# Token staging and transposes of the second half placed beside the first half's last FFN and LN chain, without the barrier between the halves

### What does this kernel compute?

```python
# x: (8, 4096, 1024) float32
x = x + attn_a(layernorm(x))     # one head of width 1024, causal; scores / sqrt(1024); w_o
x = x + ffn(layernorm(x))        # 1024 -> 64; relu(s*W1+b1), 16 inner units each, . W2 + b2; 64 -> 1024
x = x + attn_b(layernorm(x))     # 16 heads of 64, causal; inside: LN(x + heads @ Wo) * gamma + beta
x = x + ffn(layernorm(x))        # the same FFN weights
```

### What was edited?

The barrier is taken out, and each user waits for what it needs. Staging has 12 slots instead of 4, in SBUF that chunk 15's projections set free; its first 12 loads are issued during chunk 15's attention. The second half's tiles are laid out anew, with K, Q and V of each ring slot apart. The items of chunk 15's FFN and LN are merged with the transposes of blocks 0 to 22; ScalarE evicts all of these. Blocks 23 to 29 come behind them, then projections of pair 0, and blocks 30 and 31 among these. K and Q of a pair are projected by halves of the sequence. The ones beside V in ring slots 2 and 3 are written later (`bones`).

```diff
 # plan_a: attention of chunk c
         plan.append(("S", c, 1))
+        if c == NQA - 1:
+            for b in range(STG):
+                plan.append(("bload", b))
         fill.run(reserve)
...
-    emit(f_pieces(NQA - 1))
+    return f_pieces(NQA - 1)
...
+STG = 12
...
+def kq_pieces(which, p, lo, hi):
+    return [sliced(8, 0.22, "kq", which, p, n) for n in range(lo, hi)]
 
 def proj_pieces(p):
     v = [sliced(4, 0.46, "bv", p, b) for b in range(8)]
-    out = k_pieces("k", p) + k_pieces("q", p) + v[:1] + [one(0.1, "bound", p)] + v[1:3]
+    out = []
+    for g in range(2):
+        for which in "kq":
+            out += kq_pieces(which, p, 4 * g, 4 * g + 4) + [one(0.4, "bnorm", which, p, g)]
+    out += v[:1] + [one(0.1, "bound", p)] + v[1:3]
...
-def plan_b(plan):
+def plan_b(plan, last):
     put = plan.append
 
-    def bt_pieces(n):
-        return ([one(0.0, "bload", n, t) for t in range(4)]
-                + [sliced(4, 0.21, "btr", n, t) for t in range(4)])
+    def btr(b):
+        out = [sliced(4, 0.26, "btr", b)]
+        if b + STG < 30:
+            out.append(one(0.0, "bload", b + STG))
+        return out
+
+    def blocks(lo, hi):
+        return [z for b in range(lo, hi) for z in btr(b)]
 
     put(("bconsts",))
     put(("wbload", 0))
     put(("wbload", 1))
-    first = []
-    for n in range(NQ2):
-        first += bt_pieces(n)
-    Filler(plan, first + proj_pieces(0)).rest()
+    v = [sliced(4, 0.46, "bv", 0, b) for b in range(8)]
+    pp = proj_pieces(0)
+    at = next(n for n, z in enumerate(pp) if z[1][0][0] == ("kq", "k", 0, 7, 0))
+    at_v = next(n for n, z in enumerate(pp) if z[1][0][0] == ("bv", 0, 0, 0))
+    first = (last[:3] + blocks(0, 13) + last[3:4] + blocks(13, 14) + last[4:5] + blocks(14, 15)
+             + last[5:10] + blocks(15, 21) + last[10:11] + blocks(21, 22) + last[11:13]
+             + blocks(22, 23) + last[13:] + blocks(23, 30)
+             + [one(0.0, "bload", 30), one(0.0, "bload", 31)]
+             + pp[:at] + v[:4] + blocks(30, 32) + pp[at:at_v] + v[4:5] + [one(0.1, "bound", 0)]
+             + v[5:7] + [one(0.0, "brst", 0)] + v[7:] + [one(0.0, "bneg", 0),
+             one(0.0, "wbload", 2), one(0.0, "bones")])
+    Filler(plan, first).rest()
...
 # on_scalar
     if kind == "btr":
-        return a[1] % 2 == 1
+        return a[0] < 23 or a[0] % 2 == 1
...
 # sync_program
         elif kind == "wbload":
             p = a[0]
+            q.wait_ge(P.wb_cast, 16 * 32)
+            q.wait_ge(P.p_av, step_a(NQA, 0))
...
         elif kind == "bload":
-            n, t = a
-            if n >= 1:
-                b, use = tb.bank["btr", n - 1, t]
+            blk, k = a[0], a[0] % STG
+            for old in (("v", NQA - 1, 1, 1), ("q", NQA - 1, 7)):
+                b, use = tb.bank[old]
                 q.wait_ge(P.f_mm[b], use)
...
+            lout = ("Lout", blk // 2, blk % 2)
+            q.wait_ge(P.ln_stored[tb.slot[lout][0]], 16 * tb.lout_count[lout])
+            if blk >= STG:
+                b, use = tb.bank["btr", blk - STG]
+                q.wait_ge(P.f_mm[b], use)
+            e.dma_start(out=M.bt_in[:, k, :], in_=dr["b_scr"][blk * 128:(blk + 1) * 128, :]
+                        ).then_inc(P.bt_in[k], 16)
...
-def barrier(q, tb, P):
...
 # build_nc: the barrier item between plan_a and plan_b goes
```

More of the change, by code:

```diff
@@ L201, in first_query @@
     return 128 * j if 0 <= j else 0
-def k_pieces(which, p):
-    out = []
-    for n in range(NQ2):
[L207 to L210, removed]
+def kq_pieces(which, p, lo, hi):
+    return [sliced(8, 0.22, "kq", which, p, n) for n in range(lo, hi)]
 def proj_pieces(p):
     v = [sliced(4, 0.46, "bv", p, b) for b in range(8)]
-    out = k_pieces("k", p) + k_pieces("q", p) + v[:1] + [one(0.1, "bound", p)] + v[1:3]
+    out = []
[3 more added lines that the diff above has]
+    out += v[:1] + [one(0.1, "bound", p)] + v[1:3]
     out += [one(0.0, "brst", p)] + v[3:4] + [one(0.0, "bneg", p)] + v[4:]
@@ L681, in sync_program @@
                 P.ln_stored[s], 16)
-        elif kind == "barrier":
-            barrier(q, tb, P)
         elif kind == "wbload":
             p = a[0]
+            q.wait_ge(P.wb_cast, 16 * 32)
+            q.wait_ge(P.p_av, step_a(NQA, 0))
             if p >= 2:
@@ L693, in sync_program @@
         elif kind == "bload":
-            n, t = a
-            if n >= 1:
-                b, use = tb.bank["btr", n - 1, t]
+            blk, k = a[0], a[0] % STG
+            for old in (("v", NQA - 1, 1, 1), ("q", NQA - 1, 7)):
+                b, use = tb.bank[old]
                 q.wait_ge(P.f_mm[b], use)
-            r0 = n * 512 + t * 128
-            e.dma_start(out=M.bt_in[:, t, :], in_=dr["b_scr"][r0:r0 + 128, :]).then_inc(
-                P.bt_in[t], 16)
+            lout = ("Lout", blk // 2, blk % 2)
[5 more added lines that the diff above has]
+                        ).then_inc(P.bt_in[k], 16)
         elif kind == "oload":
@@ L729, in sync_program @@
             m, g = a
-            q.wait_ge(P.d_bsq, 16 * NP)
             if m >= 2:
@@ L857, in tensor_program @@
             src = {"Ttr": "Taff", "Ftr": "Faff", "btr": "bload"}[kind], *a[:-1]
-            slot = a[1] if kind == "btr" else tb.slot[src][0]
+            slot = a[0] % STG if kind == "btr" else tb.slot[src][0]
             lnt = (M.bt_in if kind == "btr" else M.lntA if kind == "Ttr" or a[0] == "A"
@@ L864, in tensor_program @@
                 if kind == "btr":
-                    q.wait_ge(P.bt_in[slot], 16 * (a[0] + 1))
+                    q.wait_ge(P.bt_in[slot], 16 * (a[0] // STG + 1))
                 else:
@@ L1016, in tensor_program @@
                 for t in range(4):
-                    out_of_bank(("btr", n, t))
+                    out_of_bank(("btr", 4 * n + t))
                 q.wait_ge(P.wb_in[p % 2], 48 * (p // 2 + 1))
@@ L1042, in tensor_program @@
                 for t in range(4):
-                    out_of_bank(("btr", v, t))
+                    out_of_bank(("btr", 4 * v + t))
                 q.wait_ge(P.wb_in[p % 2], 48 * (p // 2 + 1))
@@ L1068, in tensor_program @@
             qo, q0 = first_query(g), 512 * i
+            if g == 0:
+                q.wait_ge(P.a_exp, step_a(NQA, 0))
+                q.wait_ge(P.d_x1, 4 * NQA)
             q.wait_ge(P.d_bsq, 16 * (p + 1))
@@ L1072, in tensor_program @@
                 mm = e.matmul(M.SB[g % 2][:, h, qo:512],
-                              M.K[64 * h:64 * h + 64, p % NR, kc * 128:(kc + 1) * 128],
-                              M.Q[64 * h:64 * h + 64, p % NR, q0 + qo:q0 + 512], start=True,
+                              M.K[p % NR][64 * h:64 * h + 64, kc * 128:(kc + 1) * 128],
+                              M.Q[p % NR][64 * h:64 * h + 64, q0 + qo:q0 + 512], start=True,
                               stop=True, tile_position=(64 * h, 0))
@@ L1086, in tensor_program @@
             out_of_bank(("bv", p, kc // 4))
-            q.wait_ge(P.d_bconst, 3)
+            q.wait_ge(P.d_bconst, 3 if p % NR < 2 else 4)
             for h in range(2):
@@ L1091, in tensor_program @@
                                   M.attB[:, g % 3, h, t * 128:(t + 1) * 128],
-                                  M.VB[:, p % NR, kc, h, 0:65], start=(n == 0 and t == 0),
+                                  M.VB[p % NR][:, kc, h, 0:65], start=(n == 0 and t == 0),
                                   stop=(n == cnt - 1), skip_group_check=True)
@@ L1350, in vector_program @@
             q.on(e.memset(M.sel32[64:128, 16:32], 1.0)).then_inc(P.d_bconst, 1)
-            q.on(e.memset(M.VB[:, :, :, :, 64:66], 1.0)).then_inc(P.d_bconst, 1)
-        elif kind == "btr" and a[2] == 3 and not on_scalar(kind, *a):
-            n, t = a[:2]
+            q.on(e.memset(M.VB[0][:, :, :, 64:66], 1.0))
+            q.on(e.memset(M.VB[1][:, :, :, 64:66], 1.0)).then_inc(P.d_bconst, 1)
+        elif kind == "bones":
+            b, use = tb.bank["btr", 31]
+            q.wait_ge(P.f_mm[b], use)
+            for k in range(2):
+                q.wait_ge(P.x1_stored[k], 32 * NQA // 2)
+                q.wait_ge(P.ln_stored[k], 16 * sum(
+                    1 for old, (s, _) in tb.slot.items() if old[0] == "Lout" and s == k))
+            q.on(e.memset(M.VB[2][:, :, :, 64:66], 1.0))
+            q.on(e.memset(M.VB[3][:, :, :, 64:66], 1.0)).then_inc(P.d_bconst, 1)
+        elif kind == "btr" and a[1] == 3 and not on_scalar(kind, *a):
             bk, freed = in_bank(it[:-1])
-            r0 = n * 512 + t * 128
+            r0 = a[0] * 128
             q.on(e.tensor_copy(M.BT[:, :, r0:r0 + 128], bk.bitcast(BF16).rearrange(
@@ L1360, in vector_program @@
             x = (nth[it] - 1) // 8
-            dst = (M.K if which == "k" else M.Q)[:, p % NR, n * 512:(n + 1) * 512]
+            dst = (M.K if which == "k" else M.Q)[p % NR][:, n * 512:(n + 1) * 512]
             if not on_scalar(kind, *a):
@@ L1368, in vector_program @@
                 gone = x // 4 - 1
```

(43 more changed lines are left out.)

### What did one profiled run look like?

How to read it: one execution, slowest core, us unless ns; L and a number is a source line. 1 busy time by engine, 2 the same in 40 slices (tenths; PEclk the granted TensorE clock), 3 DMA queues, 4 the chain that set the end, 5 groups by cost and what they waited for, 6 DMA issues and landing times.

```text
span 2725.2 us, 54321 instructions; the slowest of 8 cores (2710.6 to 2725.2 us)
## 1 busy us (share of the span) xinstructions
PE 2263.2 (83%) x21482; PEld 1365.2 (50%) x21482; DVE 1238.2 (45%) x2585; ACT 1481.8 (54%) x1917; POOL 533.8 (20%) x552
## 2 busy tenths in 40 slices
PE   4787889889999974789998999898997888887773
PEld 2355456556666642455554646455564444444431
DVE  3166665555554445333222232323222466665655
ACT  2232223222223221258888888787887777786640
POOL 0000000000000000000010000000002577676676
PEclk9999899999999986799999999999998899998895
DMA  8034443212111112400000000000003112121221
GB/s 285 31 92 95 102 92 86 70 59 66 55 55 40 40 39 85 109 19 8 17 15 13 21 7 17 10 19 7 8 6 107 69 71 81 53 83 49 86 79 47
DMA packets 62295, 156.09 MB, mean 57 GB/s; under 512 B 7969, under 2 KB 24353, under 8 KB 61538
## 3 DMA queue, kind: packets, MB, share of 16 engines
q1 hardware_dynamic: 59184, 143.68, 15.9%
q0 software_dynamic: 1024, 8.39, 2.4%
q10 hardware_dynamic: 1842, 0.54, 0.1%
HBM read 110.64 MB, written 58.72 MB: 62 GB/s over the span
## 4 chain that ended last, share of the span: by engine, by line
PE 62%; DVE 14%; POOL 8%; issue 6%; ACT 5%; DMA 3%; ACTq 0%; SPq 0%; POOLq 0%; DVEq 0%
PE F L1021 10%; PE SB L1072 10%; PE AVB L1090 8%; PE AV L970 7%; PE SA L951 7%; PE F L1049 5%; DVE bnst L1138 3%; POOL ff L818 3%; PE F L927 3%; PE F L1061 3%; ACT attB L1615 3%; PE F L913 2%; POOL ytB L824 2%; POOL xtB L827 2%; PE F L871 1%
## 5 line engine op out<-in xcount | busy, mean ns | idle before, releaser
L1615 ACT ACTIVATE attB<-SB,negCB 128x1024 bf16<-128x1024 f32 (+3 forms) x1152 | 1154.5, 1045 | 274.8 <-PE SB L1072 268.7
L1090 PEld LDWEIGHTS AVB<-VB,attB 128*128 128x128 bf16 x8448 | 385.7, 99 | 258.0 <-issue 136.5
L1090 PE MATMUL AVB<-VB,attB 128*128 128x65 bf16 x8448 | 459.9, 196 | 48.3 <-POOL attB L803 36.4
L1072 PE MATMUL SB<-Q,K 64*128 64x512 bf16 (+3 forms) x2304 | 440.5, 378 | 58.9 <-ACT attB L1615 58.1
L1574 ACT ACTIVATE attA<-SA,cst 128x256 bf16<-128x256 f32 x272 | 125.0, 467 | 341.6 <-PE SA L951 338.1
L803 POOL TENSOR_SCALAR_AFFINE_SELECT attB<-attB 128x256 bf16<-128x256 bf16 x256 | 106.1, 418 | 983.6 <-ACT attB L1615 983.4
L1021 PE MATMUL F<-BT,wrB 128*128 128x512 bf16 x1024 | 288.6, 384 | 10.9 <-DVE K L1364 6.8
L970 PE MATMUL AV<-Va,attA 128*128 128x512 bf16 x1056 | 285.1, 396 | 0.0
L951 PE MATMUL SA<-qbA,XT 128*128 128x256 bf16 (+1 forms) x2176 | 275.0, 271 | 4.9 <-ACT attA L1574 4.9
L1242 DVE TENSOR_TENSOR asum<-asum,attA 128x256 f32<-128x256 f32 (+1 forms) x256 | 106.7, 417 | 326.2 <-ACT attA L1574 323.1
L951 PEld LDWEIGHTS SA<-qbA,XT 128*128 128x128 bf16 x2176 | 210.1, 99 | 83.2 <-issue 10.2
(11 more groups left out here) (149 smaller groups left out, 2402.2 us busy)
## 6 DMA issues: line engine op xcount, KB each, us to landing
xp<-x SPq DMA_DIRECT2D x64, 512.0 KB, 6.0
xs<-xp SPq DMA_DIRECT2D x32, 512.0 KB, 3.2
xtB<-xs SPq DMA_DIRECT2D x32, 512.0 KB, 6.9
out<-xtB SPq DMA_DIRECT2D x32, 512.0 KB, 3.6
b_scr<-lntA SPq DMA_DIRECT2D x32, 256.0 KB, 2.8
K<-b_scr SPq DMA_DIRECT2D x32, 256.0 KB, 4.1
c_scr<-ctxT SPq DMA_DIRECT2D x64, 128.0 KB, 1.9
CTX<-c_scr SPq DMA_DIRECT2D x8, 1024.0 KB, 5.7
```

The lines of the kernel that those rows point to most:

```text
L1072: mm = e.matmul(M.SB[g % 2][:, h, qo:512], M.K[64 * h:64 * h + 64, p % NR, kc * 128:(kc + 1) * 128], M.Q[64 * h:64 * h + 64, p % NR, q0 + ...
L1090: mm = e.matmul(M.AVB[:, h, 66 * t:66 * t + 65], M.attB[:, g % 3, h, t * 128:(t + 1) * 128], M.VB[:, p % NR, kc, h, 0:65], start=(n == 0 a ...
L1615: q.on(e.activation(M.attB[:, g % 3, :, qo:512], M.SB[g % 2][:, :, qo:512], AF.Exp, bias=M.negCB[:, 8 * p + i:8 * p + i + 1])).then_inc(P. ...
```

### What were the times without the change?

| | |
|---|---|
| time, median of 3 (lowest to highest) | 2737.04 us (2727.45 to 2989.66) |
| profiled execution, its own time | 2726.74 us |
| its span on the slowest core (core 2) | 2725.2 us |
| spans of all cores | 2710.6 to 2725.2 us |
| busy: TensorE, VectorE, ScalarE, GpSimd | 2263.2, 1238.2, 1481.8, 533.8 us |
| mean granted TensorE clock, core 2 | 0.935 |

### What did the forecast say?

One dependent chain between the halves was taken as the bound: 42 us if transposes were free, less 17 us chain delay and some 2 us for clock, about 23 us off about 2732, so 2709 us; range 2692 to 2725 us.

### Faster or slower?

Run time went down by 1.4%.

| | before | after |
|---|---|---|
| times of separate runs | 2726.68, 2727.45 and 2737.04 us | 2691.99, 2692.43 and 2695.74 us |
| ratio after / before | | 0.9864, 95% interval 0.9829 to 0.9900 |
| profiled: slowest core's span | 2725.2 us (core 2) | 2690.4 us (core 6) |
| mean granted clock | 0.935 on core 2 | 0.945 on core 6 |

The kernel is about 37 us faster (2730 x 0.0136), the interval allows 27 to 47. That is under 2%, and clear of noise.

A forecast was written before the change was run, and what follows sets the result against it.

The forecast's parts named there:

- A dependent chain bounds the kernel there: Between the halves: one dependent chain, not any engine's sum, sets the time; second-half attention can't start before about 1180.71 us.
- A ceiling of 42 us: Between the halves: barrier and load latency 12 us plus transposes 41 us, less 9 x 1.16 us for blocks not hidden.
- In-order ScalarE pushes the chain back: Chunk 15's FFN: thirteen evictions at 1.17 us precede the first FFN transposition, moving it from 1054.5 to about 1067 us.
- Blocks 13 to 22 would add another 4 to 5 us to the chain: Chunk 15's FFN: these blocks, interleaved with its steps through the same two banks, add some 4 to 5 us.
- Another 2 us for first projections at the lower clock: Start of the second half: TensorE stays sparse beside the chain; first projections at half clock would cost some 2 us more.
- Seven blocks right behind the chain at 1.16 us each: After the FFN and LN chain: 7 of the 32 transpositions come right after it, two blocks taking 2.32 us.
- The sum: Stretch between the halves: 42 - 17 = 25 us, about 23 us with the clock's cost, so 2709 us from about 2732.
- The way to the slower side: Pair 0's projections: low clock makes 51 us about 80, chain pushed back 30 us, about 2749 us; slower by over 2% 0.02.
- The clock alone: Rival in the filler experiment, between the halves: merged work's higher clock gives most of the gain, 20 us or more.

### Why was the prediction right, and which term was off?

In short: about 23 us less was forecast, and 37 us less was measured. The mechanism was right and the gain too small: the terms that missed were costs priced too high, and the time came out at the lower edge of the range.

The main cause of the outcome: the time between the first half's last attention product and the second half's first exponential went from 137.9 us to 104.0 us on the slowest core, because 23 of the 32 token transposes run beside the last chunk's FFN and LN chain, and because barrier, load latency and load pace are off the path. With the rest of the change kept but all transposes behind the chain (evicted by ScalarE and VectorE in turn), the stretch took 116.3 us as the median of the cores and the kernel 2710.9 us, against 2692.4 us. So, in medians of the cores, 17.3 us of the 29.6 us come from what isn't merging (no barrier, early loads, twelve slots) and 12.3 us from the merging.

Point by point:

- **A dependent chain bounds the kernel there, and shortening it shortens the kernel.** Right. The rest of the second half took 1544.2 us after and 1544.5 us before on the slowest core. The slowest core's span fell by 34.8 us, of which 33.9 us are this stretch.
- **A ceiling of 42 us if the moved transposes were free.** It was not reached, as forecast: the stretch gave 33.9 us.
- **In-order ScalarE pushes the chain back.** Right in kind and in size for its first part. ScalarE had the FFN's statistics ahead of the evictions and got them at 1052.8 us. Thirteen evictions were counted ahead of the first FFN transposition, at 1.17 us each; with two banks it had to wait for twelve, which took 1.05 us each. It came at 1065.8 us; about 1067 was forecast, and 1054.5 was before. With seven blocks put ahead of those statistics the stretch was 97.5 us instead of 104.0 us. So of the 18.8 us that merging gave with those seven blocks ahead (116.3 to 97.5), the change as made left 6.5 on the table.
- **Blocks 13 to 22 would add another 4 to 5 us to the chain.** This term missed: they added nothing. From the first FFN transposition to the end of the last LN tile it took 22.0 us before and 21.8 us after. Two things cancel. The blocks cost some 2.5 us (21.8 here against 19.3 at full clock without them). That loss lies where FFN steps and blocks take turns in the two banks: 1.2 us from the first FFN transposition to the first elementwise step, and 1.3 us in the output products, two of which wait for ScalarE's eviction of a block. The elementwise steps, with six blocks beside them, took 5.9 us in each of the three kernels (before, with the filler, after). And the mean granted clock was 0.87 over this part, 1.00 for the first 14.2 us of it, where it had been 0.50: the FFN's input product took 1.03 us instead of 1.87 us. That the clock is worth this much was measured apart: the kernel before with TensorE's gaps filled by matmuls that nobody reads ran the same part in 19.3 us, 2.7 us less. So the chain ended 11.7 us later and not 17 us.
- **Another 2 us for first projections at the lower clock.** This didn't come. TensorE was read as sparse beside the chain, though the change itself put work into those gaps. The first projection took 6.9 us, at a granted clock of 1.00, where it had taken 7.4 us.
- **Seven blocks right behind the chain at 1.16 us each, 8.1 us.** Too much. The first two of the seven had been put into the banks while VectorE did its statistics, and from the end of the LN to the projections it took 4.8 us.
- **The sum.** 25 us were forecast for the stretch, 33.9 us came: 5.3 us are the chain's delay, 3.4 us the blocks behind it. With the 2 us for the clock, 23 us were forecast in all, and the slowest core's span fell by 34.8 us. About 2709 us was forecast; the median of the runs is 2692.4 us, at the lower edge of the range 2692 to 2725, so the range held by less than 1 us. The 37 us by the runs (interval 27 to 47) and the 34.8 us of the two traces agree within that interval.
- **The way to the slower side**, a low clock through the projections, did not occur: they ran at a granted clock of 1.00 (0.99 before) and took 53.8 us to the first exponential with two blocks among them, where 51.3 us before and 2.3 us for two blocks make 53.6. Its price of 80 us for the projections was low: TensorE was busy 45 of the 51 us before at nearly full clock, so by that row half clock would make some 96 us of them (an estimate).

The clock alone was the strongest rival. Filling TensorE's gaps in the kernel before shortened the stretch by 3.6 us only and left the time within noise (ratio 0.9990, 0.9970 to 1.0011). The filler held the clock at 1.00 in the chain, but in the block transposes it was 0.70 to 0.86, so the full rate isn't priced there. The Trainium skill, page "TensorE: Matmul & The Clock Gate", section "What's actually happening", describes a gate that is throttled by default and opened by activity. The traces agree: 0.50 over 17.6 us where the chain left TensorE mostly idle, 1.00 with the filler matmuls in the same place.

What the parts other than the merging gave is seen in two runs without it. With the first twelve loads issued only behind the chain the stretch was 122.9 us instead of 116.3 us; with early loads but four slots it was 122.8 us. The Trainium skill, page "DMA: Bandwidth & Descriptors", section "Rules for kernel authors", advises to issue a transfer early and wait for it late, since the fixed cost then overlaps; here that was worth 6.6 us, with twelve slots to load into. The barrier alone was not tried: the two runs show 10.8 us (133.6 to 122.8) for the missing barrier together with four early loads.

Open: the seven blocks put ahead of the statistics saved 6.2 to 6.7 us of the stretch on each core, but the measured time was 2690.5 us against 2692.4 us, and the runs can't tell a full 6.5 us from none. In the traces the rest of the second half took 3.0 us more with it (1540.9 against 1537.9 us, medians of the cores), and why is not known. K and Q by halves was not tried alone; the projections took the forecast time with it.

### What carries over to other kernels?

When work is merged into a dependent chain, look for where each engine's order puts it relative to a wait: here ScalarE stood idle for 8 us with first one and then two finished blocks in the banks, because the item ahead was one that it had to wait for. Put fill ahead of the wait, not only between the steps after it; here that shortened the stretch by 6.5 us, though the runs don't show how much of it reaches the time. And when a phase change shows a gap, price its parts apart: here the barrier with the latency of the first loads was worth 10.8 us, the depth of staging another 6.5 us, and the merging 12.3 us. Then reckon with what each part does to the others: the merged work also raised TensorE's clock in the chain, and that paid back what the blocks cost there.

### What did the runs show of the hardware that was not expected?

- The transposes raised the clock by themselves. With all blocks behind the chain TensorE did nothing but transposes against the identity from 1079.5 to 1108.3 us (core 4); the granted clock was 0.50 in the first 5.5 us and 0.93 in the other 23.3, and eight transposes fell from 1.01 us to 0.62 us. The Trainium skill, page "TensorE: Matmul & The Clock Gate", section "Part 4: PE-mode transpose", says of TensorE's transposes, from one kernel, that the full rate does not engage for them. In this kernel it did, and the measurement decides.
- With waits for loads of mostly 0.7 to 1.6 us between pairs of blocks, the same transposes stayed at the lower level much of the time: 0.54 over 41.2 us on the slowest core before, 0.54 to 0.78 over all cores, against 0.85 to 0.91 with all blocks behind the chain and their loads early. So a slow load seems to cost twice, once as a wait and once as a slower engine: 1.29 us a block on that core before, 0.96 us with the loads ahead. No run changes the one without the other.
- The stretch took the same time on all eight cores where no block waited for a load (104.0 us on each after the change), and differed by 6.6 us among them before, where most waited (131.3 to 137.9). It isn't a rule: with four slots the blocks waited too, and four cores agreed within 1.2 us.
